# Eight landing slots for the weights, six weights a chunk, and the verdict on the low halves one chunk earlier

**Profile.** One profiled execution on the slowest core, in us unless ns is written; L12 is line 12 of the kernel. 1 busy time (PEld: TensorE's weight loads), 2 busy tenths in 40 slices (PEclk: granted clock), 3 DMA queues, 4 the chain that ended last, 5 costly groups with the idle time before them and its releaser, 6 DMA issues.

```text
span 1346.6 us, 21116 instructions
## 1 busy us (share of the span) xinstructions
PE 1304.7 (97%) x6982; PEld 1106.3 (82%) x6982; DVE 994.4 (74%) x2475; ACT 773.2 (57%) x1668; POOL 562.1 (42%) x601
## 2 busy tenths in 40 slices
PE   6899999998999999999999999999999999999998
PEld 5677888877888888888888888888888888888876
DVE  6844453227987886878788989897887778687996
ACT  5734343226665566566566655665575657565762
POOL 1222222226535463544445535544554545345432
PEclk9899999998999999999999999999999999999999
DMA  6639676230251271136113733452144126203332
GB/s 199 210 139 329 253 285 228 82 98 23 72 142 56 64 200 59 25 87 197 45 33 98 226 95 104 133 148 64 48 135 117 48 64 183 77 9 79 118 94 94
DMA packets 117454, 160.15 MB, mean 119 GB/s; under 512 B 18528, under 2 KB 68192, under 8 KB 116832
## 3 DMA queue, kind: packets, MB, share of 16 engines
q1 hardware_dynamic: 117344, 158.77, 39.2%
HBM read 120.86 MB, written 37.88 MB: 118 GB/s over the span
## 4 chain that ended last, share of the span: by engine, by line
PE 87%; DVE 6%; issue 2%; DMA 2%; ACT 1%; POOL 1%; SPq 0%; ACTq 0%; DVEq 0%; POOLq 0%
PE s_ps L1378 14%; PE a_ps L1402 13%; PE y_ps L1417 13%; PE s_ps L1360 13%; PE gu L542 12%; PE t_ps L1391 9%; PE s_ps L1361 6%; PE y L557 5%; PE s_ps L1368 2%; DVE pT L1304 1%; DVE pbuf L1297 1%; DMA raw<-in_wg 1%; DMA wqkvT_scratch<-stage 1%; DVE yacc L1326 1%; DMA xt<-xT_scratch 0%
## 5 line engine op out<-in xcount | busy, mean ns | idle before, releaser
L1217 ACT CAST pT<-t_ps 128x512 fp32r<-128x512 f32 x288 | 164.8, 587 | 149.2 <-PE t_ps L1391 119.7
L1360 PE MATMUL s_ps<-wT,xt 128*128 128x512 f32 x672 | 238.8, 396 | 0.3 <-DMA xt<-xT_scratch 0.3
L1304 DVE TENSOR_TENSOR pT<-t_ps,pT 128x512 fp32r<-128x512 f32 x288 | 195.2, 685 | 41.7 <-ACT pT L1217 40.1
L1297 DVE CUSTOM_DVE_ANT_0 pbuf<-s_ps,hide 128x128 f32<-128x128 f32 (+7 forms) x256 | 191.4, 750 | 37.6 <-PE s_ps L1378 34.9
L1205 ACT ACTIVATE pbuf<-pbuf,least 128x128 f32<-128x128 f32 (+7 forms) x256 | 199.2, 782 | 6.7 <-DVE least L1297 6.7
L1378 PE MATMUL s_ps<-k_low,q 128*128 128x512 f32 (+3 forms) x768 | 195.2, 369 | 6.9 <-DVE k_low L1284 3.3
L1417 PE MATMUL y_ps<-woT,aT 128*128 128x512 f32 x768 | 187.8, 393 | 1.2 <-DVE yacc L1322 0.9
L1361 PE MATMUL s_ps<-wT,xt 128*128 128x256 f32 x672 | 188.0, 280 | 0.0
L1402 PE MATMUL a_ps<-pT,v_low 128*128 128x512 f32 x624 | 176.6, 403 | 0.5 <-DVE pT L1304 0.5
L1417 PEld LDWEIGHTS y_ps<-woT,aT 128*128 128x128 f32 x768 | 141.6, 188 | 31.2 <-issue 1.9
L1391 PE MATMUL t_ps<-ident,pbuf 128*128 128x128 f32 x1152 | 156.3, 274 | 5.7 <-DVE pT L1304 5.6
(11 more groups left out here) (129 smaller groups left out, 2216.2 us busy)
## 6 DMA issues: line engine op xcount, KB each, us to landing
xt<-xT_scratch SPq DMA_DIRECT2D x56, 512.0 KB, 4.2
wT<-wqkvT_scratch SPq DMA_DIRECT2D x48, 512.0 KB, 7.4
woT<-woT_scratch SPq DMA_DIRECT2D x32, 512.0 KB, 6.1
lb<-l_scratch SPq DMA_DIRECT2D x64, 256.0 KB, 4.5
wqkvT_scratch<-stage SPq DMA_DIRECT2D x24, 512.0 KB, 3.3
xT_scratch<-xT SPq DMA_DIRECT2D x4, 2048.0 KB, 7.1
woT_scratch<-stage SPq DMA_DIRECT2D x16, 512.0 KB, 2.9
raw<-in_wqkv SPq DMA_DIRECT2D x24, 256.0 KB, 4.1
```

The source lines that it names most:

```text
L1217: act.copy(pT[:, k % PT_RING, 0, :], t_ps[:, k % 2, :]).then_inc(pthi_done, 1)
L1297: dve.tensor_tensor_reduce(weights(it, u, h), s_ps[:, slot, 0:cols(u)], hide[:, NST * P - cols(u):], 1.0, HIDDEN, ALU.add, ALU.min, accum_ ...
L1304: dve.tensor_tensor(pT[:, k % PT_RING, 1, :], t_ps[:, k % 2, :], pT[:, k % PT_RING, 0, :], ALU.subtract).then_inc(ptlo_done, 1)
L1360: pe.matmul(s_ps[:, slot, 0:REP * D], lhs, wT[:, wp, c, 0:REP * D], start=first, stop=final)
```

**Timings so far.**

| | before |
|---|---|
| time, median of 3 runs (range) | 1345.33 us (1344.91 to 1350.14) |
| the profiled execution's own time | 1348.42 us |
| span of the profiled execution | 1346.6 us |
| busy in the span: TensorE matmul, VectorE, ScalarE, GpSimd | 97%, 74%, 57%, 42% |
| granted TensorE clock, mean of the span | 0.992 |
| granted TensorE clock, 0 to 20, 20 to 60, 60 to 280 us | 1.00, 0.87, 1.00 |
| TensorE busy, 20 to 40, 40 to 60, 60 to 80 us | 13.00, 20.00, 17.56 us |
| VectorE busy, the same stretches | 10.98, 19.73, 11.47 us |
| ScalarE busy, the same stretches | 12.37, 16.65, 9.35 us |

**Task.**

```python
def _qlinear(x, wq, scale):
    W = (wq.astype(jnp.float32) - ZERO_POINT) * scale[:, None]
    return jnp.einsum('bsd,hd->bsh', x, W)
...
gate = jax.nn.silu(_qlinear(x, wq_gate, s_gate))
up = _qlinear(x, wq_up, s_up)
return _qlinear(gate * up, wq_down, s_down)
...
xn = _layernorm(x, axis=-1)
s = _L0_attn_ref(xn, ...)
g = _silu(_L0_ffn_ref(xn, ...))
x = x + s * g
```

**Change tried.** The weights get eight landing slots instead of four: the four of `raw` and the four halves of the two `stage` tiles, which are not yet in use while the weights are loaded. All eight opening tiles are loaded without a wait, ahead of the scales. Six tiles a chunk are loaded and converted instead of five, so that the 33 are spread over chunks 0 to 4 with only one in chunk 4; the verdict falls at the end of chunk 4 instead of chunk 5, and the staging of the attention weights also begins a chunk earlier. The second tile of the next token group is turned in chunk 5 instead of chunk 4, and the loads of the first two tiles of that group no longer go out unguarded. The first two staged tiles wait for the last low half of a weight.

```diff
-JUDGED = 6
+JUDGED = 5
...
-TURN_CHUNKS = ((2, 4, 7, 9), (2, 4, 6, 8), (2, 4, 6, 8), ())
+TURN_CHUNKS = ((2, 5, 7, 9), (2, 4, 6, 8), (2, 4, 6, 8), ())
...
-    return [i for i in range(OPENING + 5 * s, OPENING + 5 * s + 5) if i < len(WEIGHTS)]
+    return [i for i in range(OPENING + 6 * s, OPENING + 6 * s + 6) if i < len(WEIGHTS)]
...
+    WEIGHT_RING = RAW_RING + 2 * STAGE_RING
...
-        raw_in = [sem(f"raw_in{i}") for i in range(RAW_RING)]
+        raw_in = [sem(f"raw_in{i}") for i in range(WEIGHT_RING)]
...
+        def raw_slot(r):
+
+            return r % WEIGHT_RING if r < len(WEIGHTS) else (r - len(WEIGHTS)) % RAW_RING
+
+        def raw_uses(r):
+
+            return sum(raw_slot(q) == raw_slot(r) for q in range(r + 1))
+
+        def raw_before(r):
+
+            return max((q for q in range(r) if raw_slot(q) == raw_slot(r)), default=None)
+
         def raw_tile(r):
-            return raw[:, r % RAW_RING, :].rearrange("p (c n) -> p c n", c=KC)
+            slot = raw_slot(r)
+            if slot >= RAW_RING:
+                return stage[:, (slot - RAW_RING) // 2, (slot - RAW_RING) % 2].bitcast(F32)
+            return raw[:, slot, :].rearrange("p (c n) -> p c n", c=KC)
...
             def load_x(k):
-                if k >= TPG + X_RING:
-                    sp.wait_ge(turned, k - X_RING + 1)
+                if k >= TPG:
+                    sp.wait_ge(turned, k - (X_RING if k >= TPG + X_RING else TPG) + 1)
...
             def load_raw(r):
-                if r >= RAW_RING:
-                    sp.wait_ge(lo_done, r - RAW_RING + 1)
-                dst = raw[:, r % RAW_RING, :]
+                if raw_before(r) is not None:
+                    sp.wait_ge(lo_done, raw_before(r) + 1)
+                dst = raw_tile(r).rearrange("p c n -> p (c n)")
...
-            for r in weights_in(-1)[:RAW_RING]:
+            for r in weights_in(-1):
                 load_raw(r)
...
-            for r in weights_in(-1)[RAW_RING:]:
-                load_raw(r)
...
             def high_of_staged(j):
                 r = len(WEIGHTS) + j
-                act.wait_ge(raw_in[r % RAW_RING], 16 * (r // RAW_RING + 1))
+                act.wait_ge(raw_in[raw_slot(r)], 16 * raw_uses(r))
+                if j < STAGE_RING:
+                    act.wait_ge(lo_done, len(WEIGHTS))
...
                 if n == JUDGED - 1:
                     pe.wait_ge(any_low_done, 1)
-                    pe.wait_ge(xlo_done, TPG + 2)
+                    pe.wait_ge(xlo_done, TPG + 1)
```

More of the change, by code:

```diff
@@ L233, in load_x @@
             def load_x(k):
-                if k >= TPG + X_RING:
-                    sp.wait_ge(turned, k - X_RING + 1)
+                if k >= TPG:
+                    sp.wait_ge(turned, k - (X_RING if k >= TPG + X_RING else TPG) + 1)
                 sp.dma_start(x_tile(k), x[k]).then_inc(x_semaphore(k), 16)
             def load_raw(r):
-                if r >= RAW_RING:
-                    sp.wait_ge(lo_done, r - RAW_RING + 1)
-                dst = raw[:, r % RAW_RING, :]
+                if raw_before(r) is not None:
+                    sp.wait_ge(lo_done, raw_before(r) + 1)
+                dst = raw_tile(r).rearrange("p c n -> p (c n)")
                 if r < len(WEIGHTS):
                     kind, c = WEIGHTS[r]
-                    sp.dma_start(dst.bitcast(I32), {"g": wg, "u": wu, "d": wd}[kind][c]).then_inc(raw_in[r % RAW_RING], 16)
+                    sp.dma_start(dst.bitcast(I32), {"g": wg, "u": wu, "d": wd}[kind][c]).then_inc(raw_in[raw_slot(r)], 16)
                 else:
                     j = r - len(WEIGHTS)
-                    sp.dma_start(dst, wqkv[j] if j < QKV_TILES else wo[j - QKV_TILES]).then_inc(raw_in[r % RAW_RING], 16)
+                    sp.dma_start(dst, wqkv[j] if j < QKV_TILES else wo[j - QKV_TILES]).then_inc(raw_in[raw_slot(r)], 16)
             def store_staged(j):
@@ L307, in high_of_weight @@
                     act.wait_ge(consts_zero, 5)
-                act.wait_ge(raw_in[i % RAW_RING], 16 * (i // RAW_RING + 1))
+                act.wait_ge(raw_in[raw_slot(i)], 16 * raw_uses(i))
                 act.activation(weight_place(i, 0), raw_tile(i).bitcast(I32), ACT.Identity,
```

**Effect.** Change in run time: -0.44%.

The changed kernel takes 1340.94 us (median of 6 runs, 1339.42 to 1343.69) against 1346.38 us of the kernel before in the same comparison. The ratio is 0.9956, with a 95% interval of 0.9942 to 0.9970: 5.4 us, or 0.4%, faster. The profiled execution took 1340.65 us, with a span of 1338.9 us.

A forecast was written before the change was run, and what follows sets the result against it. TensorE was taken as the limit almost everywhere except the opening. The verdict 9.5 us earlier, less added work, gains 3.5 us; a clock fall takes up to 2.7; 2.3 taken, so about 1343 us, range 1338 to 1346.5.

The forecast's parts named there:

- The first step: In the opening, most of TensorE's 7.00 us wait for a ScalarE result goes; about 2 us stay.
- The second step: At the verdict, VectorE becomes the limit at 61.5 us; TensorE, ready at about 55, waits about 6 us.
- the estimate's base: The kernel before, where VectorE had the verdict at 70.2 us; the 61.5 us estimate was worked out from it.
- GpSimd's interference: Ahead of the verdict on VectorE, counted within about 4 us of work that one chunk less takes away.
- The hand-overs between ScalarE and VectorE: Ahead of the verdict, they were to add about 0.8 us to VectorE's time.
- The third step: Verdict product 9.5 us earlier, but one short chunk (3.73 + 1.83 us) and one turned tile (0.44 us) behind it: gain 3.5 us.
- The fourth step: After the new wait at the verdict, the clock may fall and take back up to 2.7 us of the gain.

**Why the prediction was right, and where a reason and a size were off.**

**The cause of the gain: the store of xT no longer falls just ahead of weight loads that are needed soon.** Before, the 2 MB store went out at 27.97 us and took 8.8 us to land. A weight load issued behind it at 28.44 us was ready for ScalarE only at 37.43 us, and ScalarE, which works in order, had to convert that weight and the next before the activation that TensorE wanted. In the kernel before:

```profile
27.59 0.33 SPq L244 DMA_DIRECT2D raw<-in_wu  x1
...
28.44 0.43 SPq L244 DMA_DIRECT2D raw<-in_wd  x1
...
37.43 0.72 ACT L309 ACTIVATE wdT<-raw,minus_zero_point 128x512 fp32r<-128x512 int32 x1 [4.73 <-DMA raw<-in_wd]
...
39.03 0.67 ACT L342 ACTIVATE hf<-gu,s_col 128x512 f32<-128x512 f32 x1
```

TensorE waited 7.00 us, and its next twelve products took 5.49 us instead of 2.80. The runs show this cause from two sides. With the store alone moved behind the last weight load, in the kernel before with its four slots, the time fell from 1346.87 to 1341.05 us (ratio 0.9961); in its trace the product that brings TensorE the verdict (whether any low half is not zero) came 71.00 - 64.11 = 6.9 us earlier. With the eight slots alone, the time fell to 1340.64 us (0.9959). The whole change reached 0.9956.

The slots work through time and not through the order of issue. SyncE issues in order, and with four slots the load of weight 12 (the tiles are numbered from 0 in the order of their loads), just ahead of the store, had to wait for a free slot until 27.59 us. With the eight slots alone the order is the same, but the loads ahead of the store find a free slot sooner, weight 12 at 16.52 us: the store goes out at 16.89 us, and weight 13, issued behind it at 17.36 us, isn't converted before 31.37 us.

From the issue of the late load to its use 37.43 - 28.44 = 9.0 us passed, beside medians of 2.7 to 3.6 us from issue to landing for the weight loads of the first 50 us. The Trainium skill says in "DMA: Bandwidth & Descriptors" (Issuing engines are not separate DMA queues) that transfers all run on the same 16 DMA engines and interleave, whichever engine started them. The trace agrees with this.

**The first step, that most of the 7.00 us goes and about 2 us stay, since ScalarE must still convert the weights queued ahead, was right in what it measured, but its reason failed in part.** 1.75 us stayed, with ScalarE waiting for no transfer between 20 and 60 us. It is the sixth weight a chunk that leaves it: with eight slots and five weights a chunk no such wait is left. The reason given was that weights 8 to 13 would now be loaded ahead of the store. Weights 8 to 12 had been so before; weight 13 stays behind it with the eight slots alone, where the wait vanishes, and goes ahead of it with four slots and six weights a chunk, where the wait grows to 8.65 us. What counts is how long before its use a load behind the store goes out.

**The second step, that the verdict becomes the limit, at 61.5 us, and a wait of about 6 us returns, had the right direction and the wrong size.** VectorE had the verdict at 56.84 + 0.70 = 57.5 us, 4.0 us earlier than the 61.5, and TensorE waited 1.32 us for it. TensorE itself was ready at 56.3 us, 1.3 us later than the 55 of the prediction. Two terms make up most of the 4.0 us; this is an account from the traces, and no run tests it term by term.

- The opening ran 1.9 us earlier than the estimate's base, which was the profiled execution of before. The first chunk's 24 products took 5.85 us and not 7.58. Nothing that the engines do up to here explains that: with the eight slots alone, their work up to the end of the first twelve products is the same and the 24 took 8.12 us. But the other kernel with eight slots and six weights a chunk also took 5.85 us, and the four that lack one or both took 7.44 to 8.12, so one trace of each can't show that it is only a spread between executions.
- GpSimd's interference stayed in the estimate at 1.1 us in each of three chunks. Before, each of the four low halves of h (the gated product) that GpSimd made between 40 and 70 us held up a VectorE instruction, which took 1.71 to 1.79 us instead of about 0.69. In the changed kernel this happened only once of the three times. In the other two GpSimd was the one that waited, with instructions of 4.46 and 4.03 us.

```profile
34.77 4.46 POOL L236 TENSOR_TENSOR hT<-hf,hT 128x512 fp32r<-128x512 f32 x1 [6.10 <-ACT hT L365]
...
36.21 0.69 DVE L429 SCALAR_TENSOR_TENSOR wuT<-raw,wuT 128x512 fp32r<-128x512 int32 x1
...
42.37 1.62 POOL L236 TENSOR_TENSOR hT<-hf,hT 128x512 fp32r<-128x512 f32 x1 [3.15 <-ACT hT L365]
...
42.77 1.78 DVE L441 TENSOR_TENSOR gbuf<-gbuf,wdT 128x512 int32<-128x512 int32 x1
```

These rows are from the timeline of the kernel after. At 34.77 us GpSimd began while VectorE was busy with back-to-back instructions; VectorE kept its 0.69 us and GpSimd took 4.46. It ended at 39.23 us, 1.1 us after the start of VectorE's first pause (38.09 to 38.90 us). At 42.37 us GpSimd began first; it took 1.62 us and VectorE's next instruction with two inputs 1.78. The Trainium skill says in "SBUF — State Buffer" (SBUF: two separate sides) that a VectorE instruction with two SBUF inputs and a GpSimd instruction that reads SBUF share a pair of ports as an exclusive lock, which whoever starts first keeps for its whole instruction. By that rule each overlap has one loser, and the trace agrees: 1.78 us for the one, 4.46 us for the other, here through a whole row of VectorE instructions.

The hand-overs between ScalarE and VectorE, allowed at 0.8 us, cost VectorE three waits of 0.80, 0.80 and 1.18 us. That works the other way, and it is partly offset by the 1.2 us that VectorE had also been idle before between 40 and 70 us. In all 61.5 - 1.9 - 2.2 + 0.8 = 58.2 us, which leaves 0.7 us unexplained.

**The third step, that one short chunk and one turned tile (6.0 us) now lie behind the verdict, was right.** (A short chunk is one without the passes over the low halves.) The verdict product came 71.00 - 57.59 = 13.4 us earlier, so 7.4 us were left.

**The fourth step, that the clock may fall after the wait at the verdict and take back up to 2.7 us, held in size, at 1.8 us, but by luck: the fall came elsewhere.** The granted clock stayed at 1.00 through the wait of 1.32 us at the verdict, and the down products behind it took 2.85 us. It was at 0.50 between 64 and 66 us, after the branch, where TensorE had been idle for 2.15 us, and sixteen products took 5.51 us instead of 3.73. (It also fell in chunk 2, behind the wait of 1.75 us, but there TensorE had time to lose, as it waited for the verdict later.) With the 7.4 us and a branch that took 0.3 us less, that makes 7.4 - 1.8 + 0.3 = 5.9 us, against 5.84 us by which the attention stage began earlier. The forecast of 2.3 us, against 5.4 us by the medians, was too small mainly by one term, the time of the verdict, which was set 4 us too late. Whether the 1.9 us of the first chunk among them belong to the change or to the two profiled executions is not shown.

**What the other two parts are worth.** Six weights a chunk with the verdict left at the sixth chunk, on eight slots, took 1345.0 us, 4.4 us more than five weights a chunk: the waits of 1.75 and 1.56 us in chunk 2 come back (the second was 0.65 us with five), with twelve products at 4.61 us instead of 2.80. The earlier verdict then brings about 4 us (1.8 to 6.6). So these two parts nearly cancel. With four slots, where the wait behind the store grows to 8.65 us and the verdict waits 4.37 us, together they make the kernel slower (1349.25 us, ratio 1.0020).

**What to carry to other kernels.**

Before adding buffers for loads that come late, look at what else was issued just ahead of them: a large store that nobody waits for can be moved behind the loads, and here one moved line was worth as much as four new slots. Slots help in another way: a load issued long before its use can come late without harm. Where an engine works in order, count what stands in its queue in front of the result that the critical engine wants; more work a step finishes the whole earlier but each step's result later. Where two engines can block each other, a traced duration of one side tells what it lost that time, not what it loses each time.

**What the runs showed of the hardware.**

TensorE's slow stretches didn't follow the length of the idle time ahead of them. After the branch, which every kernel passes, the sixteen products that follow took 3.97 us before (idle 2.44 us) and 3.96 us with the store moved (1.79 us), but 5.50 us with the eight slots alone (1.94 us), 5.51 us after the change (2.15 us) and 5.50 us in the kernel with six weights and the verdict at the sixth chunk (2.36 us). With four slots, six weights a chunk and the earlier verdict, they took 3.97 us with no idle time recorded ahead of them; there the twelve products before the branch were the slow ones (5.00 us, behind a wait of 4.37 us). In chunk 2 an idle time of 1.75 us was followed by a granted clock of 0.50 (the changed kernel) and one of 1.65 us by full speed (four slots, store moved). The rows of the kernel after and then of the kernel before, over the same 20 us, and of the kernel after where the clock was low in chunk 2 and behind the branch (busy time of PE, PEld, DVE, ACT and POOL, granted clock, share of the DMA engines, GB/s):

```profile
60.00:80.00 20.00, 17.85 (x73) 14.06 (x72) 7.00 (x13) 5.84 (x10) 4.28 (x7) 0.91 0.44 158
```

```profile
60.00:80.00 20.00, 17.56 (x80) 14.02 (x79) 11.47 (x19) 9.35 (x19) 3.74 (x4) 1.00 0.40 134
```

```profile
34.00:36.00 2.00, 2.00 (x7) 1.54 (x6) 2.00 (x5) 1.93 (x4) 1.23 (x1) 0.50 0.58 171
...
64.00:66.00 2.00, 2.00 (x6) 1.51 (x6) 0.00 (x0) 0.00 (x0) 0.00 (x0) 0.50 0.00 0
```

Both stretches of 20 us have the branch in them with an idle time of over 2 us; one has a mean clock of 0.91 and the other of 1.00. A cost of some 1.5 to 1.8 us thus comes and goes between kernels whose pauses are nearly of one length, and what decides it is not shown. In one trace, a difference of that size is not evidence for the edit that came with it. The first twelve products of the kernel spread as well, from 3.04 to 5.31 us over the six profiled kernels, though the granted clock stands at 1.00 from 14 to 18 us in all of them; what slowed them is not shown.
